# Scores of the first pair in PSUM during the threshold search, masking and rounding on VectorE, denominators asked for later, gate evicted in one piece

## What was changed

During up and gate, TensorE makes both halves of up and then both halves of gate, and ScalarE evicts gate as one tile of 1024 columns; ScalarE's half of the swap between the partition halves comes one unit later. The group sums and the group minima take absolute values straight from `keys`, so the multiplications by the sign are gone; the comparison tile `cmp` moves from PSUM to SBUF, and ScalarE copies the scores of the first two chunks into two PSUM banks that are free during the search. The first two units of the down stage and `keep` read them there, and the first pair's units multiply from there. VectorE now also rounds the masked scores (`keep_high`), at other places in its order. The copy of the denominators (`den_sb`) is made after unit 6 and their reciprocal after unit 10 of a pair, instead of after units 3 and 6. Unit 5 of the first pair is no longer split.

```diff
--- before
+++ after
@@ -47,9 +47,10 @@
 FETCH_AT = 36
 STAYS = 12
 SPILLED = UNITS - STAYS
-SPLIT = tuple(q for q in range(5, UNITS) if q % 2 == 1)
+SPLIT = tuple(q for q in range(7, UNITS) if q % 2 == 1)
 COUNT_AFTER = tuple(range(118, 126))
-SWAP_AFTER = 51
+SWAP_AFTER = 52
+INTO_AFTER = (60, 61)
 FIRST_AFTER = (60, 61)
 HT = TOK // 2
 NG = HT // G
@@ -252,6 +253,7 @@
         stay = [put(stage(r), f"stay{i}", [P, 3, 2, CH]) for i, r in enumerate((r_of, r_yf))]
         s = stage(r_fold)
         stay.append(put(s, "stay2", [P, 2, 2, CH]))
+        cmp = put(list(s), "cmp", [P, RATIO, NG])
         res = put(s, "res", [P, 2, TPC, D])
         den_sb = put(s, "den_sb", [NCH, CH])
         bdown_hi = put(s, "bdown_hi", [P, D], F32R)
@@ -296,13 +298,13 @@
         cnt = sb("cnt", [P, RATIO])
         tau = sb("tau", [P, 1])
         warm = sb("warm", [P, 1])
-        vth = sb("vth", [P, 3])
+        vth = sb("vth", [P, 2])
         rden = sb("rden", [P, TPC, NCH])
         assert top[0] <= nc.sbuf_usable_end, (top[0], nc.sbuf_usable_end)
 
         gsum, gpen = bank[1][:, 0:NG], bank[1][:, NG:2 * NG]
         hit, low = bank[1][:, 2 * NG:2 * NG + RATIO], bank[1][:, 3 * NG:3 * NG + 1]
-        cmp = bank[2].rearrange("p (r q) -> p r q", r=RATIO)
+        vth_other = bank[1][:, 5 * NG:5 * NG + 1]
         ident = cst_sb[:, C_ID:C_ID + P]
         ones = cst_sb[:, C_ONE:C_ONE + P]
         gb_chunk = gb8[:, :, :].rearrange("p b c -> p (b c)")
@@ -397,6 +399,7 @@
 
         fetched = [sem(f"fetched{i}") for i in range(BACK)]
         kept_ready = sem("kept_ready")
+        sorted_ready = sem("sorted_ready")
         half_sorted = sem("half_sorted")
         swapped_act = sem("swapped_act")
         first_made = sem("first_made")
@@ -445,6 +448,14 @@
             if i < 0 or i >= STAYS - RING:
                 return held[:, q % RING]
             return (stay[0], stay[1], stay[2])[i // 3][:, i % 3]
+
+        def factors_of(n):
+
+            return keys_ps[:, 2 * CH:4 * CH] if n == 0 else wide_ps[n % 2][:, :]
+
+        def chunk_bank(c):
+
+            return bank[2 + c] if c < 2 else bank[4 + c % 4]
 
         def hid_at(q):
 
@@ -584,11 +595,11 @@
 
             for q in range(UNITS):
                 pool.wait_ge(silu_ready, 2 * q + 2)
-                pool.wait_ge(gate_kept, 2 * q + 2)
+                pool.wait_ge(gate_kept, q + 1)
                 if q >= RING:
                     pool.wait_ge(put_off[q % RING], 16 * min(q // RING, SPILLED // RING))
                 if q == SPILLED:
-                    pool.wait_ge(gate_mm, 2 * 3 * KT)
+                    pool.wait_ge(gate_mm, 3 * KT)
                 nc.gpsimd.tensor_tensor(product_at(q).rearrange("p s c -> p (s c)"), silu[:, q % 2], gate[:, q % 2],
                                         ALU.mult).then_inc(pair_made, 1)
                 if q in ROUND_AFTER:
@@ -799,13 +810,19 @@
                 if q >= 2:
                     act.wait_ge(pair_made, q - 1)
                 for s in range(2):
-                    cols = slice(CH * s, CH * (s + 1))
                     act.wait_ge(up_mm, 2 * q + s + 1)
-                    nc.scalar.activation(silu[:, q % 2, cols], bank[4 + s], ACT.Silu,
+                    nc.scalar.activation(silu[:, q % 2, CH * s:CH * (s + 1)], bank[4 + s], ACT.Silu,
                                          bias=cols_sb[:, V_UP + k:V_UP + k + 1]).then_inc(silu_ready, 1)
-                    act.wait_ge(gate_mm, 2 * q + s + 1)
-                    nc.scalar.activation(gate[:, q % 2, cols], bank[6 + s], ACT.Identity,
-                                         bias=cols_sb[:, V_GATE + k:V_GATE + k + 1]).then_inc(gate_kept, 1)
+                act.wait_ge(gate_mm, q + 1)
+                nc.scalar.activation(gate[:, q % 2], wide_ps[1][:, :], ACT.Identity,
+                                     bias=cols_sb[:, V_GATE + k:V_GATE + k + 1]).then_inc(gate_kept, 1)
+
+            def into_psum(c):
+
+                if c >= 4:
+                    act.wait_ge(hid_ready, KT * (c // 2 - 1))
+                    act.wait_ge(kept_lo_ready, c - 3)
+                nc.scalar.copy(chunk_bank(c), gated[:, CH * c:CH * (c + 1)]).then_inc(gated_ps, 1)
 
             for q in range(UNITS):
                 factors(q)
@@ -813,26 +830,17 @@
                     act.wait_ge(half_sorted, 1)
                     nc.scalar.copy(swapped[0:E, HT // 2:], keys_ps[E:P, HT // 2:]).then_inc(swapped_act, 1)
                     nc.scalar.copy(swapped[E:P, HT // 2:], keys_ps[0:E, HT // 2:]).then_inc(swapped_act, 1)
+                if q in INTO_AFTER:
+                    act.wait_ge(sorted_ready, 1)
+                    act.wait_ge(scores_dup, 64)
+                    into_psum(INTO_AFTER.index(q))
                 if q in ROUND_AFTER:
                     round_input(2 + ROUND_AFTER.index(q))
 
-            act.wait_ge(gate_mm, 2 * UNITS)
+            act.wait_ge(gate_mm, UNITS)
             act.wait_ge(silu_ready, 2 * UNITS)
-            act.wait_ge(gate_kept, 2 * UNITS)
+            act.wait_ge(gate_kept, UNITS)
             ov = out.rearrange("b (c j p) d -> (b c) p j d", j=TPC, p=P)
-
-            def keep_high(c):
-
-                act.wait_ge(kept_ready, c + 1)
-                nc.scalar.activation(kept[:, CH * c:CH * (c + 1)], bank[4 + c % 4],
-                                     ACT.Copy).then_inc(kept_hi_ready, 1)
-
-            def into_psum(c):
-
-                if c >= 4:
-                    act.wait_ge(hid_ready, KT * (c // 2 - 1))
-                    act.wait_ge(kept_lo_ready, c - 3)
-                nc.scalar.copy(bank[4 + c % 4], gated[:, CH * c:CH * (c + 1)]).then_inc(gated_ps, 1)
 
             def evict(n, s):
 
@@ -858,13 +866,9 @@
                     act.wait_ge(down_mm, SPLIT[j - 2] + 1)
                 nc.scalar.activation(hid_hi[:, j % 2], hid_at(SPLIT[j]), ACT.Copy).then_inc(high_made, 1)
 
-            for c in range(2):
+            for c in range(2, 4):
                 into_psum(c)
             nc.scalar.activation(wdown_hi[:, :, :], odd_down, ACT.Copy).then_inc(wdown_high, 1)
-            for c in range(2):
-                keep_high(c)
-            for c in range(2, 4):
-                into_psum(c)
             act.wait_ge(h2_lo, NCH)
             act.wait_ge(ld_cst, 16)
             nc.scalar.copy(row_sel[:, :], cst_sb[:, C_ROW:C_ALL]).then_inc(row_sel_ready, 1)
@@ -875,17 +879,11 @@
                     evict(n - 1, 1)
                 if q in SPLIT:
                     round_high(SPLIT.index(q))
-                if n == 0 and k in (10, 11):
-                    keep_high(k - 8)
-                if n == 1 and k in (8, 9):
+                if n == 1 and k in (11, 12):
                     act.wait_ge(den_read, 1)
-                    into_psum(k - 4)
-                if n == 1 and k in (13, 14):
-                    keep_high(k - 9)
+                    into_psum(k - 7)
                 if n == 2 and k in (2, 3):
                     into_psum(k + 4)
-                if n == 2 and k in (8, 9):
-                    keep_high(k - 2)
                 if n >= 1 and k == 15:
                     store(n - 1)
             evict(NPAIR - 1, 0)
@@ -1290,20 +1288,16 @@
             v.tensor_tensor(sv[:, :, 1], sv[:, :, 0], pv[:, :, 1], ALU.min)
             link(v.tensor_tensor(sv[:, :, 0], sv[:, :, 0], pv[:, :, 1], ALU.max))
 
-            sign = cst_sb[:, C_SGN:C_SGN + 1]
-            link(v.tensor_reduce(gsum, keys[:, :].rearrange("p (q g) -> p q g", g=G), AX.X, ALU.add))
-            link(v.tensor_scalar(gsum, gsum, sign, None, ALU.mult))
+            link(v.tensor_reduce(gsum, keys[:, :].rearrange("p (q g) -> p q g", g=G), AX.X, ALU.add,
+                                 apply_absolute_value=True))
+            dve.sem_inc(sorted_ready, 1)
+            dve.wait_ge(h2_lo, NCH)
 
             def smallest(r):
 
                 per = NG // len(SHIFTS)
-                part = bank[3][:, per * G * (r % 2):per * G * (r % 2 + 1)].rearrange("p (q g) -> p q g", g=G)
-                v.tensor_reduce(gmin[:, per * r:per * (r + 1)], part, AX.X, ALU.min)
-
-            def positive(r):
-
-                n = HT // len(SHIFTS)
-                v.tensor_scalar(bank[3][:, n * (r % 2):n * (r % 2 + 1)], keys[:, n * r:n * (r + 1)], sign, None, ALU.mult)
+                part = keys[:, per * G * r:per * G * (r + 1)].rearrange("p (q g) -> p q g", g=G)
+                v.tensor_reduce(gmin[:, per * r:per * (r + 1)], part, AX.X, ALU.min, apply_absolute_value=True)
 
             for r in range(len(SHIFTS)):
                 last = r == len(SHIFTS) - 1
@@ -1316,36 +1310,40 @@
                 link(v.tensor_tensor(cmp[:, 0:n, :], gsum.unsqueeze(1).broadcast_to([P, n, NG]),
                                      trial.unsqueeze(2).broadcast_to([P, n, NG]), ALU.is_ge))
                 v.tensor_reduce(cnt[:, 0:n], cmp[:, 0:n, :], AX.X, ALU.add).then_inc(cmp_done, 1)
-                positive(r)
-                if r >= 1:
-                    smallest(r - 1)
```

(100 more changed lines are left out.)

## The program it belongs to

```python
x = query                                         # (4, 1024, 128): 4096 tokens of 128 channels
h = layernorm(x) * (1 + ca) + sa
x = x + ga * fourier_attention(h)                 # projections, rfft, top 64 frequencies, irfft
xt = (layernorm(x) * (1 + cb) + sb).reshape(4096, 128)
scores = softmax(xt @ Wr + br, axis=-1)           # 4096 x 64 experts
order = argsort(-scores, axis=0)                  # each expert's scores sorted over the tokens
group_score = sorted_scores.reshape(64, 64, 64).sum(axis=1)   # sums of 64 neighbours
mask = tokens in the 1024 best groups of all experts
fs = where(mask, scores, 0); fs = fs / (fs.sum(-1) + 1e-6)
up, gate = xt @ Wup + bup, xt @ Wgate + bgate     # 64 experts of 32 hidden units
h = silu(up) * gate * fs[:, :, None]
x = x + gb * (h @ Wdown + fs @ bdown)
```

## Baseline

| | before |
|---|---|
| time, median of 3 (lowest to highest) | 455.06 us (454.8 to 455.8) |
| profiled execution: time, span | 455.71 us, 453.9 us |
| TensorE busy | 411.0 us (91%) |
| VectorE busy | 391.5 us (86%) |
| ScalarE busy | 286.0 us (63%) |
| GpSimd busy | 263.2 us (58%) |
| chain that ended last | VectorE 50%, TensorE 29%, issue 11%, GpSimd 6%, ScalarE 2% |

### One profiled run, no edit

How to read it: one execution, slowest core, us unless ns; L and a number is a source line. 1 busy time by engine, 2 the same in 40 slices (tenths; PEclk the granted TensorE clock), 3 DMA queues, 4 the chain that set the end, 5 groups by cost and what they waited for, 6 DMA issues and landing times.

```text
span 453.9 us, 5283 instructions
## 1 busy us (share of the span) xinstructions
PE 411.0 (91%) x1632; PEld 283.1 (62%) x1632; DVE 391.5 (86%) x790; ACT 286.0 (63%) x527; POOL 263.2 (58%) x124
## 2 busy tenths in 40 slices
PE   2889998999879999999999997997779989999895
PEld 2564458446658888888888886774435555565553
DVE  5996687589999999999999999989998588896772
ACT  4217754233989999999999998884633333524220
POOL 0000228400028998899889987686837756667562
PEclk9989999999989999999999999899999999999999
DMA  8723000000068444444546787000179878971003
GB/s 253 307 93 132 2 0 2 0 1 0 1 175 243 186 186 186 194 177 189 205 191 249 283 318 279 4 0 1 48 273 301 304 258 251 386 264 46 0 1 92
DMA packets 26222, 69.02 MB, mean 152 GB/s; under 512 B 2769, under 2 KB 11601, under 8 KB 25426
## 3 DMA queue, kind: packets, MB, share of 16 engines
q1 hardware_dynamic: 21696, 66.56, 40.9%
q10 hardware_dynamic: 4498, 2.12, 1.6%
HBM read 37.21 MB, written 29.36 MB: 147 GB/s over the span
## 4 chain that ended last, share of the span: by engine, by line
DVE 50%; PE 29%; issue 11%; POOL 6%; ACT 2%; DMA 1%; SPq 0%; DVEq 0%; POOLq 0%; ACTq 0%
DVE keys_ps L1195 6%; POOL hid_lo L615 6%; DVE keys_ps L1196 5%; PE keys_ps L1752 5%; PE keys_ps L1603 5%; DVE keys L1199 3%; DVE keys L1198 3%; DVE keys_ps L1187 2%; PE keys_ps L1746 2%; PE keys_ps L1469 2%; DVE swapped L1199 2%; DVE keys L1188 2%; DVE swapped L1198 2%; DVE xn L930 2%; PE keys_ps L1747 2%
## 5 line engine op out<-in xcount | busy, mean ns | idle before, releaser
L592 POOL TENSOR_TENSOR held<-silu,gate 128x1024 f32<-128x1024 f32 x56 | 134.7, 2412 | 23.2 <-ACT gate L807 16.3
L804 ACT ACTIVATE silu<-wide_ps,cols_sb 128x512 f32<-128x512 f32 x128 | 88.1, 688 | 16.0 <-PE wide_ps L1688 9.4
L615 POOL TENSOR_TENSOR hid_lo<-hid,hid_hi 128x1024 fp32r<-128x1024 f32 x30 | 71.1, 2379 | 43.7 <-ACT hid_hi L859 43.7
L807 ACT ACTIVATE gate<-wide_ps,cols_sb 128x512 f32<-128x512 f32 x128 | 88.3, 690 | 1.7 <-PE wide_ps L1688 1.2
L859 ACT ACTIVATE hid_hi<-hid 128x1024 fp32r<-128x1024 f32 x30 | 31.8, 1059 | 71.3 <-DVE hid L1384 65.3
L1384 DVE TENSOR_TENSOR hid<-back,wide_ps 128x1024 f32<-128x1024 f32 x50 | 58.9, 1217 | 10.5 <-issue 8.7
L1752 PE MATMUL keys_ps<-hid,wdown_sb 128*128 128x512 f32 x136 | 63.8, 594 | 3.8 <-DVE hid L1376 2.5
L1686 PE MATMUL wide_ps<-h2hi,wup_hi 128*128 128x512 f32 x128 | 52.4, 409 | 3.1 <-ACT silu L804 2.3
L1687 PE MATMUL wide_ps<-h2hi,wgate_lo 128*128 128x512 f32 x128 | 51.4, 401 | 0.0
L1688 PE MATMUL wide_ps<-h2lo,wup_hi 128*128 128x512 f32 x128 | 51.2, 400 | 0.0
L1688 PE MATMUL wide_ps<-h2lo,wgate_hi 128*128 128x512 f32 x128 | 51.1, 399 | 0.0
(11 more groups left out here) (278 smaller groups left out, 836.5 us busy)
## 6 DMA issues: line engine op xcount, KB each, us to landing
spill<-held SPq DMA_DIRECT2D x52, 512.0 KB, 2.6
back<-spill SPq DMA_DIRECT2D x52, 512.0 KB, 4.7
x_sb<-in_x SPq DMA_DIRECT2D x8, 256.0 KB, 5.3
tabi_sb<-in_tabi SPq DMA_DIRECT2D x1, 2048.0 KB, 10.3
gated<-probt SPq DMA_DIRECT2D x4, 512.0 KB, 7.7
out_y<-res ACTq DMA_DIRECT2D x16, 128.0 KB, 2.0
w_raw<-in_wup SPq DMA_DIRECT2D x1, 1024.0 KB, 4.7
w_raw<-in_wgate SPq DMA_DIRECT2D x1, 1024.0 KB, 7.1
```

The lines of the kernel that those rows point to most:

```text
L592: nc.gpsimd.tensor_tensor(product_at(q).rearrange("p s c -> p (s c)"), silu[:, q % 2], gate[:, q % 2], ALU.mult).then_inc(pair_made, 1)
L615: nc.gpsimd.tensor_tensor(hid_lo[:, j % 2], hid_at(q), hid_hi[:, j % 2].bitcast(F32), ALU.subtract).then_inc(low_made, 1)
L804: nc.scalar.activation(silu[:, q % 2, cols], bank[4 + s], ACT.Silu, bias=cols_sb[:, V_UP + k:V_UP + k + 1]).then_inc(silu_ready, 1)
L807: nc.scalar.activation(gate[:, q % 2, cols], bank[6 + s], ACT.Identity, bias=cols_sb[:, V_GATE + k:V_GATE + k + 1]).then_inc(gate_kept, 1)
```

## On the chip

The edit hardly moved the run time (+0.31%).

The changed kernel takes 456.53 us, the kernel before 454.93 us beside it: ratio 1.0031 (95% interval 1.0022 to 1.0041), 0.3% slower where 1.1% faster was forecast. The profiled execution of after took 456.01 us, that of before 455.71 us, so the two traces show only 0.3 us of the 1.6 us between the medians.

A forecast was written before the change was run, and what follows sets the result against it. VectorE's sort and search was taken to bound the kernel until the threshold, then TensorE in the down stage. Search 2.8 + down-stage start 0.9 + denominators 2.0 - roundings 0.8 = 4.9 us gained, so 450.2 us, range 446.5 to 454.

The forecast's parts named there:

- The swap a unit later costs 0.2 us: Search: the later swap ends the 1.1 us wait for the first count, but VectorE loses 0.2 us waiting for it.
- The search gains 3.0 us: Search on VectorE, up to the threshold: the forecast had the threshold come 2.8 us earlier, the swap's 0.2 us loss included.
- the count that is no longer waited for: First search round: VectorE's 1.08 us wait for TensorE's count was expected to go, 1.1 us gained.
- the sign multiplications: Eight search rounds: removing each 0.48 us multiplication, mostly hidden, gains 0.15 us a round, 1.1 us.
- the operation on one column: Search: this 0.62 us operation falls to 0.15 us with an operand in PSUM, 0.5 us gained.
- The first two units halve: Start of the down stage on VectorE: 4.59 us halves with one operand in PSUM; the 0.73 us ScalarE wait goes.
- The start of the down stage gains 0.9 us: Down stage start: VectorE about 3 us ahead, but the first split unit still waits for rounding; 0.9 us kept.
- Denominators give 2 us: Down stage: TensorE's 1.37 us loss in the second pair, and as much in the last, gives 2 us back.
- roundings cost 0.8 us: Down stage: eight roundings of about 0.6 us move to VectorE, four in the third pair; 0.8 us charged.
- The rival of 457 us: Down stage: VectorE slowest, eight roundings (4.8 us) on the path, later gate eviction delays counts; 457 us; chance of slower 0.05.

## Afterwards

### Why the prediction was wrong

The main cause of the slowdown is the gate eviction in one piece, which the forecast put at nothing in its sum. TensorE's next first gate product has to wait for ScalarE's 1.12 us over both halves, and that eviction waits for the second gate product; the loop makes a unit 2.87 instead of 2.80 us long. Over the 52 units ahead of the swap that is about 3.6 us, and VectorE waited 3.91 us for the swap. With gate evicted in halves and all else as changed the kernel took 452.36 us, 4.2 us less than the changed kernel and 0.7% faster than before; the gate part alone on the kernel before made it 0.7% slower (458.1 against 455.36 us).

A second loss lies at the start of the down stage: with gate in halves and, besides, four roundings of VectorE moved behind the first split unit the kernel took 449.07 us, 1.1 us under the forecast. Each of the two losses is larger than the slowdown of 1.6 us. No run moved the roundings with gate still in one piece.

- *The swap a unit later costs 0.2 us, the gate eviction in one piece nothing.* This is the step that failed. VectorE's work behind the swap started 3.70 us later than before. The forecast took each part of the change by itself, at the old pace of TensorE and ScalarE, and named a later gate eviction only as something that could hold up the counts. At the old pace the estimate stands: in the four traces with gate in halves and the swap a unit later VectorE waited 0 to 0.60 us for it.
- *The search gains 3.0 us, 2.8 us with the 0.2 us of the swap taken off.* Right: 2.99 us from behind the swap to the first unit, by the count that is no longer waited for (1.08 to 0.16 us), the sign multiplications, and the operation on one column (0.62 to 0.15 us). (Eight rounds of 0.15 us are 1.2 us, not the 1.1 us of the forecast.) How much the sign multiplications gave by themselves no run shows. This cheaper search was spent on the wait ahead of it.
- *The first two units halve, because one operand moves to PSUM.* Right in the number: 4.59 to 2.48 us. The reason was too simple: of the two units before, both with two operands in SBUF, the one begun while GpSimd stood idle took 1.28 us and the one begun beside a GpSimd instruction 3.39 us; with one operand in PSUM each took 1.28 us. The Trainium skill, page "VectorE: DVE Perf Modes", section "Two Vector instructions with no wait between them", has the second SBUF input of an instruction read through an interface that VectorE shares with GpSimd; the trace agrees with it by these two times, but no run took GpSimd's work away.
- *The start of the down stage gains 0.9 us.* Wrong in sign: it lost 0.47 us. The forecast said that TensorE's gap of 1.66 us moves and grows, but not how far. Four roundings of VectorE, 2.7 us, stood ahead of unit 7 (units counted from 0), the first that is split, and the gap became 3.38 us, with the clock at the lower level for most of 4.5 us behind it. With the roundings moved behind unit 8 (and gate in halves) the gap was 0.48 us and the kernel took 449.07 us, against 452.36 us without the move. Splitting unit 5 again (gate in halves) changed nothing in the times (452.22 us).
- *Denominators give 2 us, roundings cost 0.8 us.* Nearly right: from unit 9 on 0.87 us were gained where the two terms make 1.2. The two gaps that went were 1.37 and 1.36 us, as estimated; four new ones made 1.35 us, and whether the roundings made them is not shown. A rounding took 0.68 us, not 0.6.
- *The rival of 457 us: VectorE becomes the slowest of the down stage, its eight roundings land on the path, and the later gate eviction holds up the counts.* The number came close to the measured 456.53 us, the mechanism only in part. From unit 9 to the last product the changed kernel took 100.3 us, before 101.2 us, so VectorE did not set that pace; four of the roundings did cost time, at the start of the stage. The gate eviction held up the swap, while the wait for the first count fell to 0.16 us.

The four steps make +0.3 us in the traces, the medians differ by 1.6 us; the profiled execution of before was 0.8 us above its median, that of after 0.5 us below. This rest is scatter of single executions that the two traces can't assign.

Putting the swap back by itself (gate still in one piece) gave 456.05 us: the wait for the swap fell from 3.91 to 1.17 us, but VectorE then waited 2.01 us for the first count. The lost time belonged to the longer units of TensorE, not to the place of the swap.

### What to carry to other kernels

Two evictions into one saves the engine that evicts, but it makes a buffer of two banks into one: work out the loop of last product, eviction and next first product, and if it is longer than the pace of the unit, the pace grows, here by 2.5% with TensorE busy all the time; the distance between like instructions shows it, the busy share does not. A stage that was hidden behind a longer chain is hidden only while the two meet on time; look at every meeting (a swap, a count) before giving one of them less slack. When work moves to another engine, place it behind what opens the next stage's pipeline, not ahead of it: moving four roundings from behind units 3 to 6 to behind unit 8 took 3 us off the kernel. And look at each instruction where a mean stands for a few: the two units of 4.59 us were one of 1.28 us and one of 3.39 us.

### What the runs showed of the hardware

One eviction of 1024 columns by ScalarE takes 1.12 us, two of 512 take 1.39 us together. A VectorE instruction over 128x1024 f32 with two operands in SBUF took 1.28 us when it began while GpSimd was idle and 3.39 us when it began during a GpSimd instruction; with one operand in PSUM it took 1.28 us beside GpSimd.

In the changed kernel's trace a gap of 3.38 us on TensorE was followed by a mean granted clock of 0.63 over 4.5 us, so mostly at 1.2 GHz; the three other traces with such a gap there (3.37 to 3.38 us: gate part undone, swap put back, gate in halves) show 0.62 to 0.66 over the 4.5 us behind it. In the trace with unit 5 split a gap of 2.85 us was followed by full clock (2.4 GHz), but in the trace of the kernel before a gap of 2.28 us was followed by a mean of 0.57 from 284 to 288 us. So in these traces the length of the gap alone does not tell whether the clock falls.
